# A layer kernel on 8 cores: the expert weights' low half made by GpSimd, and a new order of the first hundred steps

## The edit

The low half of the expert and gate matrices is made by GpSimd (it was VectorE), and GpSimd no longer waits for the own rows' scaling before its first step. In the list, the five idle transposes now stand ahead of the turning of the fourth own tile (they stood behind it); one copy of own rows goes from GpSimd to ScalarE; the split of the second quarter of the up weights goes from VectorE to GpSimd; the split of the first V weights stands ahead of the scaling of tiles 4 and 5, which ScalarE does; and later steps are put in another order, with other PSUM banks. The numbers of matmuls and of idle transposes are the same.

```diff
 PROLOGUE = [
     ("norm", 0, 0, None), ("scale", 0, 0, "dve"), ("scale", 0, 1, "dve"), ("root", 0, 1, None), ("scale", 0, 2, "dve"),
-    ("scale", 0, 3, "dve"), ("split", 4, 0, "dve"), ("warm", 0, 0, 1), ("warm", 0, 1, 0), ("xturn", 0, 0, 3), ("xturn", 0, 1, 6),
-    ("xturn", 0, 2, 1), ("xturn", 0, 3, 4), ("warm", 0, 2, 0), ("warm", 0, 3, 5), ("expert", 0, 0, 3), ("split", 0, 0, "pool"),
-    ("own", 0, 2, "pool"), ("own", 0, 0, "act"), ("split", 5, 0, "pool"), ("norm", 0, 1, None), ("expert", 0, 1, 4), ("expert", 0, 2, 3),
-    ("scale", 0, 7, "dve"), ("scale", 0, 6, "dve"), ("split", 5, 1, "dve"), ("expert", 0, 3, 7), ("scale", 0, 4, "act"),
-    ("scale", 0, 5, "act"), ("split", 2, 0, "pool"), ("qk", 0, 2, 6), ("qk", 0, 0, 5), ("own", 0, 3, "pool"), ("xturn", 0, 4, 4),
-    ("xturn", 0, 5, 1), ("split", 5, 2, "dve"), ("split", 5, 3, "pool"), ("up", 0, 0, 3), ("up", 0, 1, 7), ("own", 0, 1, "pool"),
-    ("hid", 0, 0, None), ("qk", 0, 1, 1), ("up", 0, 2, 5), ("hid", 0, 1, None), ("hid", 0, 2, None), ("up", 0, 3, 3), ("hid", 0, 3, None),
-    ("split", 6, 0, "pool"), ("v", 0, 0, 4), ("up", 1, 0, 6), ("v", 0, 1, 7), ("exp", 0, 0, None), ("scores", 0, 0, None),
...
+    ("scale", 0, 3, "dve"), ("split", 4, 0, "pool"), ("warm", 0, 0, 1), ("xturn", 0, 0, 3), ("xturn", 0, 1, 6), ("warm", 0, 1, 0),
+    ("warm", 0, 2, 0), ("xturn", 0, 2, 1), ("warm", 0, 3, 5), ("xturn", 0, 3, 4), ("expert", 0, 0, 3), ("split", 0, 0, "pool"),
+    ("own", 0, 2, "act"), ("own", 0, 0, "act"), ("split", 5, 0, "pool"), ("norm", 0, 1, None), ("expert", 0, 1, 0),
+    ("split", 5, 1, "pool"), ("scale", 0, 6, "dve"), ("split", 2, 0, "pool"), ("expert", 0, 2, 3), ("scale", 0, 7, "dve"),
+    ("scale", 0, 4, "act"), ("expert", 0, 3, 7), ("scale", 0, 5, "act"), ("qk", 0, 2, 6), ("qk", 0, 0, 5), ("own", 0, 3, "pool"),
+    ("xturn", 0, 4, 4), ("xturn", 0, 5, 1), ("split", 5, 2, "dve"), ("split", 5, 3, "pool"), ("own", 0, 1, "pool"),
+    ("up", 0, 0, 0), ("hid", 0, 0, None), ("up", 0, 1, 7), ("qk", 0, 1, 1), ("up", 0, 2, 5), ("hid", 0, 1, None),
+    ("hid", 0, 2, None), ("up", 0, 3, 3), ("split", 6, 0, "pool"), ("hid", 0, 3, None), ("weights", 1, 0, None), ("v", 0, 0, 1),
+    ("v", 0, 1, 5), ("up", 1, 0, 6), ("exp", 0, 0, None), ("split", 1, 0, "pool"), ("scores", 0, 0, None), ("scores", 0, 1, None),
...
 ]
@@
-            pool.wait_ge(s_xn, sum(step[0] == "scale" and step[2] < QT and step[3] == "dve" for step in STEPS))
             for kind, n, i, where in STEPS:
```

More of the change, by code:

```diff
@@ L79 @@
-    ("split", 6, 0, "pool"), ("v", 0, 0, 4), ("up", 1, 0, 6), ("v", 0, 1, 7), ("exp", 0, 0, None), ("scores", 0, 0, None),
-    ("scores", 0, 1, None), ("flip", 0, 0, None), ("flip", 0, 1, None), ("weights", 1, 0, None), ("exp", 0, 1, None), ("v", 0, 2, 3),
-    ("up", 1, 1, 6), ("exp", 0, 2, None), ("split", 1, 0, "pool"), ("scores", 0, 2, None), ("v", 0, 3, 4), ("down", 0, 0, 7),
-    ("exp", 0, 3, None), ("scores", 0, 3, None), ("hid", 1, 0, None), ("flip", 0, 2, None), ("flip", 0, 3, None), ("weights", 1, 2, None),
@@ L83 @@
[L83 to L90, removed]
@@ L91 @@
-    ("exp", 2, 3, None), ("qk", 3, 2, 4), ("flip", 2, 2, None), ("flip", 2, 3, None), ("pv", 0, 3, None),
+    ("scale", 0, 3, "dve"), ("split", 4, 0, "pool"), ("warm", 0, 0, 1), ("xturn", 0, 0, 3), ("xturn", 0, 1, 6), ("warm", 0, 1, 0),
+    ("warm", 0, 2, 0), ("xturn", 0, 2, 1), ("warm", 0, 3, 5), ("xturn", 0, 3, 4), ("expert", 0, 0, 3), ("split", 0, 0, "pool"),
+    ("own", 0, 2, "act"), ("own", 0, 0, "act"), ("split", 5, 0, "pool"), ("norm", 0, 1, None), ("expert", 0, 1, 0),
+    ("split", 5, 1, "pool"), ("scale", 0, 6, "dve"), ("split", 2, 0, "pool"), ("expert", 0, 2, 3), ("scale", 0, 7, "dve"),
@@ new lines @@
+    ("flip", 0, 0, None), ("exp", 0, 1, None), ("v", 0, 2, 3), ("up", 1, 1, 7), ("flip", 0, 1, None), ("exp", 0, 2, None),
+    ("scores", 0, 2, None), ("v", 0, 3, 4), ("down", 0, 0, 7), ("hid", 1, 0, None), ("exp", 0, 3, None), ("scores", 0, 3, None),
+    ("flip", 0, 2, None), ("down", 0, 1, 5), ("weights", 1, 2, None), ("flip", 0, 3, None), ("up", 1, 2, 1), ("up", 1, 3, 6),
+    ("hid", 1, 1, None), ("qk", 1, 0, 4), ("hid", 1, 2, None), ("qk", 1, 1, 5), ("qk", 1, 2, 1), ("qk", 2, 0, 3),
+    ("hid", 1, 3, None), ("qk", 2, 1, 5), ("weights", 1, 1, None), ("scores", 1, 0, None), ("qk", 2, 2, 4), ("flip", 1, 0, None),
@@ new lines @@
+    ("scores", 1, 1, None), ("exp", 1, 0, None), ("exp", 1, 1, None), ("down", 1, 2, 3), ("part", 0, 0, None),
+    ("exp", 1, 2, None), ("scores", 1, 2, None), ("part", 0, 1, None), ("exp", 1, 3, None), ("exp", 2, 0, None),
+    ("flip", 1, 1, None), ("scores", 1, 3, None), ("flip", 1, 2, None), ("down", 1, 3, 5), ("pv", 0, 0, None),
+    ("flip", 1, 3, None), ("scores", 2, 0, None), ("scores", 2, 1, None), ("beta", 0, 0, None), ("qk", 3, 0, 4),
+    ("weights", 2, 0, None), ("exp", 2, 1, None), ("qk", 3, 1, 7), ("scores", 2, 2, None), ("flip", 2, 0, None),
@@ L92 @@
+    ("fin", 0, 0, None), ("scores", 2, 3, None), ("pv", 0, 1, None), ("part", 0, 2, None), ("part", 0, 3, None),
+    ("flip", 2, 1, None), ("part", 0, 4, None), ("part", 0, 5, None), ("exp", 2, 2, None), ("exp", 2, 3, None),
+    ("pv", 0, 2, None), ("qk", 3, 2, 5), ("flip", 2, 2, None), ("flip", 2, 3, None), ("pv", 0, 3, None),
 ]
```

## The program it belongs to

```python
def layer(x, Wq, Wk, Wv, Wo, gate_w, up_w, down_w, expert_weight, gamma, beta):   # x: (4, 1024, 256), float32
    xn = layernorm(x)
    # attention: 16 heads of 128, causal
    q, k, v = (heads(xn @ W) for W in (Wq, Wk, Wv))
    probs = softmax(where(causal, q @ k.T * 128 ** -0.5, -inf))
    attn = merge(probs @ v) @ Wo
    # feed-forward: shared part of width 1024, and one expert matrix scaled by the two largest gates
    logits = xn @ gate_w                                        # 8 gates
    routing = top_k(logits, 2)
    shared = square(relu(xn @ up_w)) @ down_w
    y = shared + (xn @ expert_weight) * routing.sum(-1)
    return x + attn + layernorm(y) * gamma + beta
```

## Where the time went without the edit

| | before |
|---|---|
| time, median of 3 runs | 292.38 us (292.24 to 292.9) |
| the profiled execution: its time, its span | 292.32 us, 290.5 us |
| spans of the 8 cores | 289.5 to 290.5 us |
| TensorE busy | 284.8 us, 98% of the span, 1805 matmuls |
| VectorE, ScalarE, GpSimd busy | 219.3, 187.4, 172.3 us |
| TensorE share of the chain that ended last | 95% |
| granted TensorE clock, all stretches from 0 to 280 us | 1.00 |

### One profiled run, no edit

How to read it: one execution, slowest core, us unless ns; L and a number is a source line. 1 busy time by engine, 2 the same in 40 slices (tenths; PEclk the granted TensorE clock), 3 DMA queues, 4 the chain that set the end, 5 groups by cost and what they waited for, 6 DMA issues and landing times.

```text
span 290.5 us, 5374 instructions; the slowest of 8 cores (289.5 to 290.5 us)
## 1 busy us (share of the span) xinstructions
PE 284.8 (98%) x1805; PEld 258.8 (89%) x1805; DVE 219.3 (75%) x487; ACT 187.4 (64%) x392; POOL 172.3 (59%) x192
## 2 busy tenths in 40 slices
PE   7999999999999999999999999999999999999995
PEld 7789998898989898989899898989898989899994
DVE  2985564777889587878977787778785868586994
ACT  2596745646767676576767585858475866668561
POOL 1377937836486958286836685485629471737341
PEclk9999999999999999999999999999999999999998
DMA  6949113605453456355544545254615352426332
GB/s 171 240 112 199 25 48 97 165 18 135 120 147 108 120 119 140 98 127 128 153 103 102 151 117 140 70 146 119 172 47 127 78 146 55 116 57 160 88 82 72
DMA packets 25467, 33.52 MB, mean 115 GB/s; under 512 B 4832, under 2 KB 21856, under 8 KB 25312
## 3 DMA queue, kind: packets, MB, share of 16 engines
q1 hardware_dynamic: 22704, 25.21, 33.6%
q0 software_dynamic: 2496, 7.74, 10.9%
q10 hardware_dynamic: 240, 0.25, 0.3%
HBM read 12.20 MB, written 0.52 MB: 44 GB/s over the span
## 4 chain that ended last, share of the span: by engine, by line
PE 95%; DMA 2%; DVE 1%; issue 0%; DVEq 0%; SPq 0%
PE ps L614 92%; PE ps L768 2%; DMA acc_y<-x_own 2%; PE ps L640 1%; PE ps L740 0%; DVE acc_y L1082 0%; DVE stats L935 0%; DVE acc_y L969 0%; PE ps L632 0%; DVEq L169 0%; PE ps L628 0%; SPq L477 0%; DVE moments L941 0%; DVE ps L464 0%; DVE ps L455 0%
## 5 line engine op out<-in xcount | busy, mean ns | idle before, releaser
L541 POOL TENSOR_TENSOR w_lo<-w_raw_or_others,w_hi 128x512 fp32r<-128x512 f32 x32 | 41.6, 1301 | 37.1 <-ACT w_hi L795 37.0
L541 POOL TENSOR_TENSOR up_or_pT<-xq_eg_or_moved,up_or_pT 128x512 fp32r<-128x512 f32 (+2 forms) x42 | 41.8, 1020 | 33.9 <-ACT up_or_pT L795 33.7
L882 ACT ACTIVATE prob_or_up_raw<-ps,neg_max 128x256 f32<-128x256 f32 (+1 forms) x64 | 50.6, 791 | 14.1 <-DVE neg_max L1037 14.0
L1037 DVE CUSTOM_DVE_ANT_0 ps<-ps,mask 128x256 f32<-128x256 f32 (+1 forms) x64 | 52.3, 836 | 6.9 <-PE ps L614 5.9
L541 POOL TENSOR_TENSOR up_or_pT<-down_or_moved,up_or_pT 128x512 fp32r<-128x512 f32 (+2 forms) x42 | 42.0, 1015 | 17.9 <-ACT up_or_pT L795 17.8
L795 ACT ACTIVATE qk_hi<-ps 128x512 fp32r<-128x512 f32 x48 | 28.3, 596 | 25.2 <-PE ps L614 23.9
L991 DVE TENSOR_TENSOR qk_lo<-ps,qk_hi 128x512 fp32r<-128x512 f32 x32 | 22.1, 691 | 25.8 <-ACT qk_hi L795 25.7
L614 PE MATMUL ps<-w_lo,xT_hi 128*128 128x256 f32 x128 | 37.5, 293 | 0.0
L614 PE MATMUL ps<-xT_hi,w_hi 128*128 128x512 f32 x92 | 36.4, 396 | 0.0
L614 PE MATMUL ps<-w_hi,xT_lo 128*128 128x256 f32 x128 | 36.3, 284 | 0.0
L614 PE MATMUL ps<-xT_hi,w_lo 128*128 128x512 f32 x92 | 36.2, 394 | 0.0
(11 more groups left out here) (134 smaller groups left out, 653.6 us busy)
## 6 DMA issues: line engine op xcount, KB each, us to landing
xq_eg_or_moved<-blocks_or_down_raw SPq DMA_DIRECT2D x125, 80.0 KB, 2.7
down_or_moved<-blocks_or_relu SPq DMA_DIRECT2D x112, 80.0 KB, 2.1
w_raw_or_others<-w POOLq DMA_DIRECT2D x28, 256.0 KB, 4.0
w_raw_or_others<-w SPq DMA_DIRECT2D x4, 256.0 KB, 8.3
prob_or_up_raw<-up_w SPq DMA_DIRECT2D x2, 512.0 KB, 9.2
blocks_or_down_raw<-down_w SPq DMA_DIRECT2D x1, 1024.0 KB, 7.0
acc_y<-x_own SPq DMA_DIRECT2D x2, 256.0 KB, 4.1
w_raw_or_others<-x SPq DMA_DIRECT2D x2, 256.0 KB, 7.0
```

The source lines that it names most:

```text
L541: return pool.tensor_tensor(dst, raw, high.bitcast(F32), ALU.subtract)
L882: act.activation(prob_at(i), sc_cols(i), ACT.Exp, bias=neg_max[:, at:at + 1], scale=-1.0, accum_out=prob_sum[:, at:at + 1]).then_inc(s_exp, 1)
L1037: dve.tensor_tensor_reduce(out=sc_cols(i), in0=sc_cols(i), in1=mask[:, S - 2 * P * (i + 1):S], scale=1.0, scalar=MASKED, op0=ALU.add, op1= ...
```

## Timing with the edit

Change in run time: +0.91%.

The changed kernel took 294.95 us, median of 5 runs (294.45 to 295.12), against 292.24 us (292.05 to 292.9) for the kernel before, run beside it: the ratio is 1.0091, with a 95% interval of 1.0078 to 1.0103. That is 2.7 us slower. Here are the lines of the page after that answer to the table of before: the span, part 1 and the chain that ended last.

What follows compares the result with a forecast made beforehand. TensorE was taken to bound the kernel; 0.35 us from an earlier start and 0.35 us from fewer waits, mostly given back at tiles 4 and 5, left 0.1 to 0.2 us gained: 292.2 us, range 291.4 to 292.9 us.

Steps and rivals of the forecast that it cites:

- TensorE bounds the kernel and only its stalls can move the end: Whole kernel: TensorE, busy 98% of the span, keeps its work; only its few stalls in the opening can move the end.
- the expert products would start 0.35 us sooner and run 0.35 us shorter: Opening: the 24 expert products start some 0.35 us sooner and run without waits, putting TensorE 0.7 us ahead.
- the unlikely side: Slower outcome, chance 0.15: GpSimd's subtraction holds up VectorE's scaling of own tiles 2 and 3 by up to 1.1 us.
- ScalarE's scaling of tiles 4 and 5 decides what is kept at the turning: Turning of tiles 4 and 5: scaling ends perhaps 0.1 us sooner, so most of the 0.7 us is given back.
- The price of the other side: Own tiles 2 and 3: scaling held up to 1.1 us, a loss of about 0.7 us, 293.1 us; slower had chance 0.15.
- a stall of 0.2 us stays ahead of the third up product: Ahead of the third up product: two colliding subtractions, 1.28 and 1.77 us long, still meet, leaving some 0.2 us stall.
- the later order carries the shift unchanged: Later heads: the 0.1 to 0.2 us gained in the opening is carried through unchanged.

## Looking back

### Why the prediction was wrong

**The main cause.** The kernel is 2.7 us slower, and about 1.7 us of that (1.67 of the 2.07 us in the mean span) is VectorE's scaling of tiles 6 and 7, held up by two subtractions that GpSimd now does at that moment: the low halves of the second quarter of the up weights, and of the V weights. An instruction of 0.40 us took up to 2.31 us, and on the slowest core TensorE waited 1.15 and 0.49 us for the two tiles. With those two splits back in their old places and the rest of the change kept, the kernel took 293.19 us against 294.95 us. With only those two splits moved in the kernel before, it was 0.55% slower (0.31 to 0.79%), about 1.6 us. With the splits as changed and only the output of the two scalings in PSUM (the turning then reads unscaled tiles, the work is the same), they took 0.53 us each beside the same GpSimd work, and the kernel was 0.41% above before (0.06 to 0.77%) where the changed one is 0.91% above. The rest has the size of what the later order of the steps cost alone, in the kernel before: 0.37% (0.16 to 0.58%), of which 0.4 us is one wait of TensorE for GpSimd, and the remainder isn't located.

**That TensorE bounds the kernel and only its stalls can move the end: right.** It did 1,805 matmuls in 284.7 us of busy time, as before (284.8 us). The first up product came 2.10 us later in the mean of the cores, and the mean span grew by 2.07 us.

**That the expert products would start 0.35 us sooner and run 0.35 us shorter: wrong.** They started 0.58 us later in the mean of the cores (10.99 against 10.41 us). GpSimd's early subtraction overlapped VectorE's scaling of own tiles 2 and 3, which the prediction had kept for the unlikely side, on six of eight cores: the scaling took 1.66 to 1.75 us instead of 0.74 us. From the first of the products to the next step TensorE took 0.09 us less than before (3.14 against 3.23 us). The removal of GpSimd's wait for that scaling bought next to nothing: with the wait back, the products started at 10.99 us all the same, since on the core shown they then waited 0.32 us for GpSimd's low half.

**That ScalarE's scaling of tiles 4 and 5 decides what is kept at the turning: the step that failed most.** It did end about when TensorE needed it (17.51 us, with the turning of those tiles from 17.41 us on core 1). The prediction put nothing down for tiles 6 and 7, which VectorE scales and which are turned right behind. One of the two splits moved to GpSimd and the other was brought forward, so GpSimd worked from 15.07 to 18.85 us without a gap, just when VectorE had to scale, at 16.71 us. From the turning of tile 4 to the first up product the cores took 2.59 us instead of 0.92 us in the mean. The prediction knew from a row of the kernel before that a VectorE and a GpSimd instruction can hold each other up (1.77 us for 0.68 us of work); it applied that to own tiles 2 and 3 and to the third up product alone.

**The price of the other side: right in kind, wrong in place and size.** The prediction's way to a loss was a scaling held up by GpSimd, of own tiles 2 and 3, by at most 1.1 us, the longest hold that it had read in a row; that gave 293.1 us. Two GpSimd instructions without a gap held one VectorE instruction over both: on core 1 it ended 0.15 us after the second, 1.89 us late. The time lay 1.9 us above those 293.1 us: neither the hold of tile 6 nor the later order was in them.

**That a stall of 0.2 us stays ahead of the third up product: the collision stayed, the stall didn't matter.** VectorE's subtraction there still took 1.37 us beside GpSimd's, but TensorE was 2 us late by then; from the first to the third up product it took 4.33 us instead of 4.60 us.

**That the later order carries the shift unchanged: wrong by 0.4 us in the trace and about 1 us in the timed runs.** The low half of the weights needed next, made by GpSimd late, pushed back the low halves that the products of head 0 need.

**On the hold itself.** The runs show what was held and beside what, and in which form. The scaling from SBUF to SBUF takes 255 columns in 0.29 us with constants, against 0.41 us for a copy of 256 columns out of PSUM. In that fast form it was held, with an even or an odd number of columns, with scalars from SBUF or constants; written to PSUM it was held on none of the eight cores (0.53 us each time). The Trainium skill, SBUF — State Buffer, section "Who interferes with whom", says that VectorE in a two-port mode contends with GpSimd for a pair of ports that the two share, that one of them blocks fully, and that `tensor_scalar` can enter that mode. The runs agree that the scaling is held (2.29 us for 0.40 us), and on six cores it stayed held over a further GpSimd instruction. VectorE: DVE Perf Modes, in the Trainium skill, section "Mode 2×_2P — use both read ports for one tensor", asks for an even outermost dimension, or an odd one equal in source and destination. By the rows, 255 equal columns did run at nearly twice the estimated rate of a PSUM copy, so splitting a column off was no way out of that form.

### What to carry to other kernels

When work is moved to GpSimd or brought forward on it, list every VectorE instruction that then falls into the same microseconds, and look for those from SBUF to SBUF: here a scaling with one input was held (2.29 us for 0.40 us), and so was a subtraction with two (1.77 us for 0.68 us). Count with a hold over more than one GpSimd instruction where they follow each other without a gap; the price is what TensorE waits for behind it. Ask of each input of the next TensorE step, not only of the one that arrived last before, who makes it and what now stands beside its maker. A short instruction on the critical path can be taken out of the collision by its output in PSUM, at 0.53 us here instead of 0.40 us undisturbed or 2.29 us held, where its reader allows it.

### What the runs showed of the hardware

- A VectorE instruction held beside GpSimd doesn't always get its turn between two GpSimd instructions that follow each other directly. On core 1 of the changed kernel it ended 0.15 us after the second (2.29 us for 0.40 us). On core 3, in the timeline below, the scaling that began at 15.80 us ended at 16.79 us, 0.15 us after the up weights' subtraction (16.64 us), and the one of the next tile ended at 18.08 us, 0.16 us after the V weights' (17.92 us). What decides between the two isn't shown.

```profile
14.11 2.53 POOL L543 TENSOR_TENSOR up_or_pT<-prob_or_up_raw,up_or_pT 128x512 fp32r<-128x512 f32 x2 [0.41 <-ACT up_or_pT L796]
...
15.80 0.99 DVE L970 TENSOR_SCALAR w_raw_or_others<-w_raw_or_others,moments,rstd 128x256 f32<-128x256 f32 x1
...
16.60 1.32 POOL L543 TENSOR_TENSOR w_lo<-w_raw_or_others,w_hi 128x512 fp32r<-128x512 f32 x1
...
17.13 0.95 DVE L970 TENSOR_SCALAR w_raw_or_others<-w_raw_or_others,moments,rstd 128x256 f32<-128x256 f32 x1
```

- Cores of one execution differ by how these moments fall: cores 3 and 6 of the changed kernel, where no own tile was held and tiles 6 and 7 took 0.94 to 1.00 us each, had spans of 290.8 and 291.1 us, core 1 had 293.1 us. Core 4 was held too and had 291.0 us, but it had begun its turnings 0.6 us ahead of core 3 (8.16 against 8.77 us). The slowest core sets the time, so a collision that only some cores meet can be paid in full.
- Two scalar operands read from SBUF cost 0.12 us an instruction over constants: 0.41 against 0.29 us for 255 columns, 0.27 against 0.15 us for one (the kernels with the scaling in 255 columns and 1, where GpSimd does nothing beside it).
- VectorE's statistics of four tiles from SBUF took 1.39 us both beside a GpSimd subtraction (core 1 of the changed kernel, at 12.92 us, with GpSimd busy from 12.73 to 14.02 us) and with the wait and the two splits put back (core 3, at 12.32 us), where GpSimd's subtraction overlapped only the first 0.2 us: not every VectorE instruction with its input in SBUF is held.
